# Two-layer graph network: last graph's projection from centred weights, a second product for gamma, squares on ScalarE, and a new order

## The edit

For the second graph of the last pair (`GAMMA_GRAPH`) the projection uses weights and a bias whose rows have their mean taken off, so that its output comes with mean zero, and a second product with weights times gamma, centred again, gives the normalised term. A 257th column holds the epsilon, so that the sum of squares, made by ScalarE with an accumulating `Square`, is the variance; `statistics`, `mean_variance` and `centre_o` of this graph fall away. Beta is centred too. The centred weights are made in the kernel by ScalarE (means) and GpSimd (differences and products). Both halves of m are taken by ScalarE, three of the transposed-probability copies and some others go to VectorE, GpSimd takes two of the low halves of x and the rounded bias, and the order on all engines and the PSUM banks are new. The last pair's second graph is now finished ahead of its first.

```diff
+    GAMMA_GRAPH = (LAST, S - 1)
...
-        SCALAR_TAKES_PT = ((0, 1), (0, 0), (0, 2), (0, 3), (1, 0), (1, 1), (1, 3), (1, 2), (2, 1), (2, 3), (2,
-                           2), (2, 0), (3, 0), (3, 1), (3, 3), (3, 2))
-        VECTOR_TAKES_PT = ()
+        SCALAR_TAKES_PT = ((0, 1), (0, 3), (1, 2), (1, 1), (1, 3), (2, 2), (2, 3), (2, 0), (2, 1), (3, 1), (3,
+                           0), (3, 3), (3, 2))
+        VECTOR_TAKES_PT = ((0, 0), (0, 2), (1, 0))
...
+            def centred(out_, in_, negative_mean):
+
+                return nc.gpsimd.tensor_scalar(out_, in_, negative_mean, 1.0, ALU.add, ALU.mult)
+
+            def centre_wp():
+                pool.wait_ge(wproj_mean_done, 1)
+                for c in range(C):
+                    last = centred(wproj_c[:, c], wproj_sb[:, c], wproj_mean[:, c:c + 1])
+                last.then_inc(wproj_c_done, 1)
+
+            def gamma_wp():
+                pool.wait_ge(wproj_c_done, 1)
+                pool.wait_ge(vectors_loaded, DMA)
+                nc.gpsimd.tensor_tensor(wgamma[:], wproj_c[:], gamma_bc.unsqueeze(1).to_broadcast([128, C, D]),
+                                        ALU.mult).then_inc(wgamma_done, 1)
...
+            def squares1(p, s):
+
+                scalar.wait_ge(last_pr_made[s], 1)
+                nc.scalar.activation(squares[:], bank[last_pr_bank[s]][:, 0:D + 1], ACT.Square, scale=D ** -0.5,
+                                     accum_out=mean_var[1][p][:, s, 1:2]).then_inc(mean_var_done[1][s], 1)
+
+            def squares2(p, s):
+
+                scalar.wait_ge(y1_done[s], p + 1)
+                nc.scalar.activation(squares[:], bank[gamma_bank][:, 0:D + 1], ACT.Square, scale=D ** -0.5,
+                                     accum_out=mean_var[2][p][:, s, 1:2]).then_inc(mean_var_done[2][s], 1)
...
             def residual(p, s):
 
                 wait_projected(p, s)
+                if (p, s) == GAMMA_GRAPH:
+                    dve.wait_ge(mean_var_done[1][s], p + 1)
                 dve.wait_ge(x1b_done, p + 1)
...
                 dve.wait_ge(rstd_done[1][s], p + 1)
-                dve.wait_ge(og_done[s], p + 1)
-                nc.vector.scalar_tensor_tensor(y1_at(p, s), projected(p, s), rstd[1][p][:, s:s + 1], act[p][:, s],
+                if (p, s) == GAMMA_GRAPH:
+                    dve.wait_ge(gamma_made, 1)
+                    dve.wait_ge(residual_done[s], p + 1)
+                else:
+                    dve.wait_ge(og_done[s], p + 1)
+                nc.vector.scalar_tensor_tensor(y1_at(p, s), times_gamma(p, s), rstd[1][p][:, s:s + 1], act[p][:, s],
                                                ALU.mult, ALU.add).then_inc(y1_done[s], 1)
...
-            mean_variance(1, 3, 0); statistics(1, 3, 1); centre_o(3, 0); residual(3, 1); mean_variance(1, 3, 1)
-            add_layer1(3, 0); centre_o(3, 1); statistics(2, 3, 0); add_layer1(3, 1); mean_variance(2, 3, 0)
-            statistics(2, 3, 1); mean_variance(2, 3, 1); make_x2(3, 0); make_x2(3, 1)
...
+            residual(3, 0); mean_variance(1, 3, 0); statistics(2, 2, 1); centre_o(3, 0); mean_variance(2, 2, 1)
+            residual(3, 1); add_layer1(3, 1); add_layer1(3, 0); statistics(2, 3, 0); mean_variance(2, 3, 0)
+            make_x2(3, 1); make_x2(3, 0)
...
             def project_last(s, *freed):
 
                 take_bank(freed)
+                if (LAST, s) == GAMMA_GRAPH:
+                    pe.wait_ge(wproj_c_done, 1)
+                    pe.wait_ge(bias_c_done, 1)
+                    o = bank[last_pr_bank[s]]
+                    nc.tensor.matmul(o[:, 0:D + 1], bias_signs[32:33].bitcast(fp32), bias_c[32:33], start=True, stop=False)
+                    pe.wait_ge(last_oT_taken[s], 1)
+                    for c in range(C):
+                        last = nc.tensor.matmul(o[:, 0:D], last_oT[:, s, c], wproj_c[:, c], start=False, stop=(c == C - 1))
+                    last.then_inc(last_pr_made[s], 1)
+                    return
...
+            def project_gamma(s, *freed):
+
+                take_bank(freed)
+                pe.wait_ge(wgamma_c_done, 1)
+                pe.wait_ge(bgamma_c_done, 1)
+                o = bank[gamma_bank]
+                nc.tensor.matmul(o[:, 0:D + 1], bias_signs[32:33].bitcast(fp32), bgamma_c[32:33], start=True, stop=False)
+                for c in range(C):
+                    last = nc.tensor.matmul(o[:, 0:D], last_oT[:, s, c], wgamma_c[:, c], start=False, stop=(c == C - 1))
+                last.then_inc(gamma_made, 1)
...
-            transpose_probs(3, 2, (y1_done[1], 2)); attend_last(0); attend_last(1); project_last(0)
-            project_last(1, (y1_done[1], 3))
...
+            transpose_probs(3, 3, (y1_done[0], 2)); transpose_probs(3, 2, (v1_taken[3], 1)); attend_last(0)
+            attend_last(1); project_last(0, (last_oT_taken[0], 1)); project_last(1, (last_oT_taken[1], 1))
+            project_gamma(1, (y1_done[1], 3))
```

More of the change, by code:

```diff
@@ L59, in gnn_two_layer_kernel @@
         bias_rows = sb("bias_rows", [33, 2, S * D])
+        wproj_mean = sb("wproj_mean", [128, C])
+        wproj_c = sb("wproj_c", [128, C, D])
+        wgamma_mean = sb("wgamma_mean", [128, C])
+        wgamma = sb("wgamma", [128, C, D])
+        wgamma_c = sb("wgamma_c", [128, C, D])
+        bias_mean = sb("bias_mean", [33, 1])
+        bias_c = sb("bias_c", [33, D + 1])
+        bgamma_mean = sb("bgamma_mean", [33, 1])
+        bgamma_c = sb("bgamma_c", [33, D + 1])
+        beta_mean = sb("beta_mean", [128, 1])
+        beta_c = sb("beta_c", [128, D])
+        squares = sb("squares", [N, D + 1])
         bias_hi = sb("bias_hi", [33, S * D], f32r)
@@ L86, in gnn_two_layer_kernel @@
         xT_sb += [sb(f"xT_sb{p}", [128, C, S, N]) for p in range(2, PAIRS)]
-        xT_hi = sb_pairs("xT_hi", [128, C, S, N], f32r)
-        xT_lo = sb_pairs("xT_lo", [128, C, S, N], f32r)
+        xT_hi = [None] + [sb(f"xT_hi{p}", [128, C, S, N], f32r) for p in range(1, PAIRS)]
+        xT_lo = [None] + [sb(f"xT_lo{p}", [128, C, S, N], f32r) for p in range(1, PAIRS)]
         u_sb = sb_pairs("u_sb", [128, C, S, N])
@@ L102, in gnn_two_layer_kernel @@
         prob = sb_pairs("prob", [N, R, J, N])
-        oT_hi = sb_pairs("oT_hi", [128, S, C, N], f32r)
-        oT_lo = sb_pairs("oT_lo", [128, S, C, N], f32r)
+        oT_hi = [sb(f"oT_hi{p}", [128, S, C, N], f32r) for p in range(LAST)]
+        oT_lo = [sb(f"oT_lo{p}", [128, S, C, N], f32r) for p in range(LAST)]
         last_oT = sb("last_oT", [128, S, C, N])
@@ L116, in gnn_two_layer_kernel @@
         warm_up_bank = 0
[L117 to L132, removed]
-        SCALAR_TAKES_PT = ((0, 1), (0, 0), (0, 2), (0, 3), (1, 0), (1, 1), (1, 3), (1, 2), (2, 1), (2, 3), (2,
-                           2), (2, 0), (3, 0), (3, 1), (3, 3), (3, 2))
-        VECTOR_TAKES_PT = ()
-        POOL_NORMALISES = ((0, 1), (0, 0), (0, 3), (0, 2), (1, 3), (1, 0), (1, 1), (1, 2), (2, 3), (2, 1), (2,
-                           2), (2, 0), (3, 0), (3, 1), (3, 3), (3, 2))
+        v0_bank = (1, 2, 5, 4)
+        u_bank = (2, 3, 4, 3)
+        rel_bank = (2, 3, 3, 2)
+        relT_bank = (2, 4, 3, 6)
+        o0_bank = (1, 2, 4, 3)
+        x1T_bank = (1, 3, 7, 3)
+        q_bank = (1, 3, 0, 7)
+        k_bank = (0, 4, 5, 3)
+        v1_bank = (2, 2, 3, 5)
+        oT_bank = (5, 2, 3)
+        pr_bank = (4, 2, 3)
+        last_oT_bank = (4, 5)
+        last_pr_bank = (4, 5)
+        score_bank = ((0, 1, 5, 6), (4, 7, 6, 1), (0, 5, 6, 4))
+        pT_bank = ((2, 0, 2, 2), (1, 0, 5, 2), (5, 3, 5, 4), (4, 4, 5, 2))
+        last_score_bank = ((3, 7, 6, 1), (1, 6, 0, 7))
+        SCALAR_TAKES_PT = ((0, 1), (0, 3), (1, 2), (1, 1), (1, 3), (2, 2), (2, 3), (2, 0), (2, 1), (3, 1), (3,
+                           0), (3, 3), (3, 2))
+        VECTOR_TAKES_PT = ((0, 0), (0, 2), (1, 0))
+        POOL_NORMALISES = ((0, 1), (0, 3), (0, 0), (0, 2), (1, 0), (1, 2), (1, 1), (2, 2), (2, 3), (1, 3), (2,
+                           1), (2, 0), (3, 0), (3, 1), (3, 2), (3, 3))
         VECTOR_NORMALISES = ()
-        SCALAR_MAKES_X2 = ((0, 1), (0, 0), (1, 0), (1, 1), (2, 0), (2, 1))
-        VECTOR_MAKES_X2 = ((3, 0), (3, 1))
+        SCALAR_MAKES_X2 = ((0, 1), (0, 0), (1, 1), (1, 0), (2, 0), (2, 1))
+        VECTOR_MAKES_X2 = ((3, 1), (3, 0))
+        gamma_bank = 3
         wqk0_loaded = sems("wqk0_loaded", C)
@@ L156, in gnn_two_layer_kernel @@
         mask_made = sem("mask_made")
+        wproj_mean_done = sem("wproj_mean_done")
+        wproj_c_done = sem("wproj_c_done")
+        wgamma_done = sem("wgamma_done")
+        wgamma_mean_done = sem("wgamma_mean_done")
+        wgamma_c_done = sem("wgamma_c_done")
+        bias_mean_done = sem("bias_mean_done")
+        bias_c_done = sem("bias_c_done")
+        bgamma_done = sem("bgamma_done")
+        bgamma_mean_done = sem("bgamma_mean_done")
+        bgamma_c_done = sem("bgamma_c_done")
+        beta_mean_done = sem("beta_mean_done")
+        beta_c_done = sem("beta_c_done")
+        gamma_made = sem("gamma_made")
```

(143 more changed lines are left out.)

32 lines of the change are left out of this document (5 added, 27 removed).

## The computation

```python
# x: (64, 128, 256) f32, adj: (128, 128); D = 256, 8 heads of 32
def _layernorm(x, axis=-1, eps=1e-05):
    m = jnp.mean(x, axis=axis, keepdims=True)
    v = jnp.var(x, axis=axis, keepdims=True)
    return (x - m) / jnp.sqrt(v + eps)
# layer 0
q, k, v = x @ Wq.T, x @ Wk.T, x @ Wv.T
rel = adj.T * (q @ k^T);  rel = rel / norm(rel, axis=2);  L0 = rel @ v
x = _layernorm(x + L0)
# layer 1
q, k, v = split(x @ w_qkv);  attn = softmax(where(adj == 0, -inf, q k^T * scale))
o = (attn @ v) @ w_proj + b_proj
mu = mean(o);  var = mean((o - mu) ** 2)
ln = (o - mu) * rsqrt(var + 1e-5) * ln_gamma + ln_beta
L1 = o + ln
x = _layernorm(x + L1)          # the output
```

## Baseline

| | |
|---|---|
| time, median of 4 runs | 88.57 us (88.2 to 88.77) |
| the profiled execution's own time | 88.2 us |
| its span, slowest core (7) | 86.4 us |
| spans of cores 0 to 5 | 78.1 to 78.9 us, granted clock 0.974 to 0.988 |
| spans of cores 6 and 7 | 85.7 and 86.4 us, granted clock 0.822 and 0.822 |
| PE busy, core 7 | 78.0 us, 90% |
| DVE, ACT, POOL busy, core 7 | 64.1, 50.6, 45.7 us |
| PE in the chain that ended last | 84% |

### One profiled run, no edit

One profiled execution on the slowest core, in us unless ns is written; L12 is line 12 of the kernel. 1 busy time (PEld: TensorE's weight loads), 2 busy tenths in 40 slices (PEclk: granted clock), 3 DMA queues, 4 the chain that ended last, 5 costly groups with the idle time before them and its releaser, 6 DMA issues.

```text
span 86.4 us, 2053 instructions; the slowest of 8 cores (78.1 to 86.4 us)
## 1 busy us (share of the span) xinstructions
PE 78.0 (90%) x690; PEld 69.5 (80%) x690; DVE 64.1 (74%) x265; ACT 50.6 (59%) x190; POOL 45.7 (53%) x69
## 2 busy tenths in 40 slices
PE   6996999999999999999999999999999999998000
PEld 2456899999899999998999889989988989965000
DVE  0013990887599779948999797879957898796990
ACT  5010235614232439799597979789878979493200
POOL 0009602034030998458475198446998567675650
PEclk9999988888888888888888888888888888888855
DMA  2969999700000000000000000000000011003113
GB/s 38 235 211 318 331 316 338 245 11 0 0 0 0 0 11 0 4 0 0 0 0 0 8 0 0 8 8 0 0 0 0 11 61 61 0 0 121 61 61 121
DMA packets 3222, 5.57 MB, mean 64 GB/s; under 512 B 363, under 2 KB 1387, under 8 KB 3212
## 3 DMA queue, kind: packets, MB, share of 16 engines
q1 hardware_dynamic: 3212, 5.45, 20.8%
HBM read 4.40 MB, written 1.05 MB: 63 GB/s over the span
## 4 chain that ended last, share of the span: by engine, by line
PE 84%; DMA 6%; DVE 3%; issue 2%; SPq 1%; POOLq 1%; POOL 1%; DVEq 0%
PE bank L726 39%; PE bank L896 10%; PE bank L716 9%; DMA xT_sb<-packed 6%; PE bank L873 6%; PE bank L904 6%; PE bank L828 5%; PE bank L838 3%; PE bank L950 2%; PE bank L820 1%; DVE bank L670 1%; SPq L282 1%; PE bank L933 1%; POOLq L36 1%; POOL rstd L372 1%
## 5 line engine op out<-in xcount | busy, mean ns | idle before, releaser
L474 ACT ACTIVATE prob<-bank,nmax 128x128 f32<-128x128 f32 x64 | 22.6, 384 | 0.0
L405 POOL TENSOR_TENSOR prob<-prob,rinv 128x512 f32<-128x512 f32 x16 | 16.6, 1042 | 8.9 <-DVE rinv L651 8.8
L645 DVE CUSTOM_DVE_ANT_0 bank<-bank,mask_sb 128x128 f32<-128x128 f32 x64 | 16.4, 325 | 2.2 <-PE bank L873 2.1
L372 POOL TENSOR_TENSOR rstd<-mean_var,mhalf_c 128x1 f32<-128x1 f32 (+1 forms) x20 | 11.4, 578 | 10.0 <-DVE mean_var L578 6.1
L474 ACT ACTIVATION_READ_ACCUMULATOR prob<-bank,nmax 128x1 f32 x64 | 14.2, 223 | 0.0
L481 ACT COPY prob<-bank 128x512 f32<-128x512 f32 x16 | 9.0, 593 | 4.5 <-PE bank L896 4.4
L896 PE MATMUL bank<-ident,prob 128*128 128x128 f32 x64 | 10.7, 308 | 0.0
L366 POOL TENSOR_TENSOR rnorm<-ssq,mhalf_c 128x2 f32<-128x2 f32 x4 | 3.0, 743 | 11.9 <-ACT bank L449 11.9
L645 DVE DVE_READ_ACCUMULATOR2_ANT nmax<- 128x1 f32 x64 | 9.1, 142 | 0.0
L896 PEld LDWEIGHTS bank<-ident,prob 128*128 128x128 f32 x64 | 8.2, 155 | 0.8 <-issue 0.2
L726 PE MATMUL bank<-x1T_hi,wqk_hi 128*128 128x256 f32 x32 | 7.5, 321 | 0.0
(11 more groups left out here) (112 smaller groups left out, 195.7 us busy)
## 6 DMA issues: line engine op xcount, KB each, us to landing
act<-packed SPq DMA_DIRECT2D x4, 256.0 KB, 9.9
out<-act SPq DMA_DIRECT2D x8, 128.0 KB, 1.7
xT_sb<-packed SPq DMA_DIRECT2D x3, 256.0 KB, 7.2
wqkv_sb<-packed SPq DMA_DIRECT2D x1, 768.0 KB, 9.3
w_sb<-packed SPq DMA_DIRECT2D x2, 256.0 KB, 3.2
xT_adj_sb<-packed SPq DMA_DIRECT2D x1, 320.0 KB, 6.9
wv0T_sb<-packed SPq DMA_DIRECT2D x1, 256.0 KB, 5.7
vectors<-packed SPq DMA_DIRECT2D x1, 256.0 KB, 9.6
```

The source lines that it names most:

```text
L372: nc.gpsimd.tensor_tensor(rstd[i][p][:, graphs], mean_var[i][p][:, graphs, 1], mhalf_c[:, graphs], ALU.pow).then_inc(rstd_done_, 1)
L405: nc.gpsimd.tensor_tensor(rows, rows, in_quarter(rinv, p, q).unsqueeze(len(rows.shape) - 1).to_broadcast(rows.shape), ALU.mult).then_inc(p ...
L474: last = nc.scalar.activation(prob[p][:, r, j], score_of(p, s, c, r), ACT.Exp, bias=nmax[p][:, r, j:j + 1], scale=-1.0, accum_out=rsum[p][ ...
L645: last = nc.vector.tensor_tensor_reduce(out=score, in0=score, in1=mask_sb[:], scale=1.0, scalar=LARGEST, op0=ALU.add, op1=ALU.min, accum_o ...
```

## Forecast, written ahead of the run

The prediction took TensorE on the slowest, lower-clocked core to bound the kernel: +0.40 us for the bias product and -0.1 us in the tail, together about +0.3 on 88.57, so 88.8 us, range 87.8 to 89.7.

## Measured

Change in run time: +2.2%.

The changed kernel takes 90.78 us (median of 7 runs, 90.27 to 91.04) against 88.51 us: 1.0219 times as long, 95% interval 1.0168 to 1.027, so it is slower, by about 2%. The profiled execution took 90.27 us, and its slowest core, core 3, has a span of 88.5 us (before 86.4). Cores 2, 3, 6 and 7 ran at a granted clock of 0.828 to 0.833, the others at 0.976 to 0.988. In three executions of the kernel before, no core's clock was lowered, and it took 80.95 to 81.2 us; the times above hold no such execution, and the changed kernel had none in 12.

What follows compares the result with a forecast made beforehand.

Steps and rivals of the forecast that it cites:

- What bounds the kernel: Slowest core, 7.16 to 79.61 us: TensorE sets the pace, full at 8.00 us busy in 8.00, clock 0.81.
- New orders, banks and moved copies can gain nothing there; they can only lose: TensorE's full stretch, 7.16 to 79.61 us: reordering and moved copies bring no gain; no loss was put in the sum.
- The f32 bias product at +0.40 us: Before the last product: second graph's bias product goes from f32r, 0.13 us, to plain f32, about 0.53 us.
- Gamma's product at 1.60 us: Tail after the last projection: product with gamma takes 0.53 + 1.07 us; the sum of both terms starts at 1.65.
- the tail was not 0.1 shorter: Tail behind the last projection: 4.66 us before, about 4.6 us after, with the first graph finishing last.
- The work that falls away, priced at -0.1 us: Tail: the statistics and centring that fall away are mostly replaced by other waits, leaving -0.1 us.
- The way named for the other side, 0.9 us saved by the shorter queue: Tail: slow cores matter less and VectorE's shorter queue saves some 0.9 us, giving 87.9 us; faster by over 0.5%: 0.25.

## Review

### Why the prediction was wrong

The forecast was 88.8 us, +0.3, in a range up to 89.7 us, with a change within 0.5% and a slowdown of more held about equally likely; the kernel took 90.78, +2.3. The main cause is that TensorE has no slack on the cores at the lower clock, and the change makes it wait at the start and work longer at the end. By the spans of the slowest cores, 88.5 against 86.4, the 2.1 us are: 0.8 at the start (3.48 against 2.66), 0.1 in the middle, 1.0 at the end (8.37 against 7.33), and 0.1 in which the first relations began later. With the start mended alone (the low half back on VectorE, the mask earlier) the kernel took 89.79 us, with the last graph's plain projection and statistics put back alone 89.51, with both 88.27, against 88.47 of the kernel before.

- **What bounds the kernel: right.** TensorE sets the pace from the first product to the last. The middle stretch, from the first relations' transposes to the first bias product of the last pair, took 63.57 us before and 63.63 to 63.67 in the changed kernel and every variant at the lower clock, whatever the banks, the order and the work beside it.
- **"New orders, banks and moved copies can gain nothing there; they can only lose": right as a sentence, but the loss was put at nothing, and this is the step that failed first.** The low half of the second pair's x went to GpSimd, behind its constants and the low half of m, and took 1.45 us there; TensorE stood idle for it for 0.34 us. It also stood beside VectorE's `wv_lo`, the low half of the value weights, which took 1.65 instead of 0.68 us and, with a split and a copy, came ahead of the mask, for which TensorE waited again, 0.26 us. With the mask moved ahead of the split and the copy alone, this second wait went and the first stayed. From the first relations to their transposes it took 3.48 us, against 2.66 on the slowest core before, whose clock had fallen earlier, and 2.32 on a core of the kernel before at full clock. The rows for it were in the trace before: the low half of m took 1.27 us on GpSimd, and the split product began at 11.68. Queueing these pieces on GpSimd would have shown the first stall.
- **The f32 bias product at +0.40 us: the mechanism was right, the term was half of what came.** The passes do cost 0.4: with bias products of 128 rows, all but one of them zero, product follows product after 1.58 us, against 1.19 with the f32r bias. But the kernel's product has one row, and the change of shape leaves weight loads open on both sides: bias and weighted product took 0.74 + 1.27 us, against 0.13 + 1.07 before and 0.53 + 1.05 with 128 rows. The term was +0.81. With 128 rows the whole kernel took 89.67 instead of 90.78 us.
- **Gamma's product at 1.60 us: it took 2.02,** for the same reason. The sum of both terms waited for it until 2.11 us behind the last projection, not 1.65, while the power that it also needs had been ready for 0.97 us. So the tail was not 0.1 shorter but 0.23 longer: 4.89 against 4.66 us. With 128 rows gamma's product took 1.60 us and the sum started at 1.67, as forecast.
- **The work that falls away, priced at -0.1 us: right in kind, and hidden by the late gamma product.** Two statistics, two aggregates and a centring fewer on VectorE left it waiting for TensorE (1.08 us ahead of the sum) and ScalarE. With 128-row bias products the tail was 4.46 us, 0.20 shorter than before, but the plain bias product ahead of it costs 0.4. The way named for the other side, 0.9 us saved by the shorter queue, didn't come.

Beyond the +0.3 that was forecast, the errors went one way: 0.8 us at the start, 0.4 in the bias term, 0.3 in the tail, and 0.2 (the middle, and the later first relations) for which no run gives a cause. No piece at the start was priced by when its input comes, and no product by what it does to its neighbour.

### What to carry to other kernels

Where one engine is full for 63 us on end, the two ends decide, as they did here: follow every input of the first products through the queue of the engine that now makes it, at that engine's own durations. Moving work to a less busy engine is no gain if it stands late in that queue, or slows the other one. A bias row added on TensorE is not free because it is one row: look at whether the weight loader idles ahead of it and behind it, and try the full height. An extra product that takes statistics off another engine is to be set against all that it adds: here at best 0.2 us off the tail, for 0.4 us of bias passes before it.

### What the runs showed of the hardware

- Between a product of 1 row and one of 128 rows, both f32, the weight loads were not hidden: the loader stood idle for 0.41 us and then loaded together with its product, at both changes; between products of 128 rows, one of them a padded bias, the loads began 0.26 us ahead of their product. A bias and its weighted product took 0.74 + 1.27 us with one row, and 0.53 + 1.05 us with 128 rows, at a granted clock of 0.81. "Step-by-step: what each phase is for" in TensorE: Matmul & The Clock Gate (the Trainium skill) says that a weight load is pulled ahead of running products when the row groups don't conflict or it targets the background buffer; the trace shows it pulled ahead at equal height and not at the change of height.
- TensorE: Matmul & The Clock Gate (the Trainium skill), under "LDWEIGHTS (loading the stationary operand)", says that a load's time goes by columns and not by rows. The trace agrees roughly: the row of two one-row loads covers 0.34 us, and that of four 128-row loads 0.87 us, so 0.17 and 0.22 us each if the rows are shared out evenly; single loads aren't told apart.
- An fp32 subtraction of 128x512 on VectorE took 0.68 us alone and 1.65 us beside one of GpSimd, which took 1.45. At the mended start, VectorE's took 1.32 us beside GpSimd's `m_lo` of 1.26, and TensorE didn't wait for it.
- The lowered clock came at different times on different cores: in the profiled execution of the changed kernel core 7 was granted 0.81 from 11 us on, core 3 still 1.00 up to 12 us, and cores 0, 1, 4 and 5 kept a mean of 0.976 to 0.988.
